# Spline weights ahead of the base product, a fourth normed tile on GpSimd, and another split of the last block

### What is the reference?

```python
h = silu(x_flat) @ W_base.T + b_base + sigmoid(x_flat[..., None] * bases).reshape(b, hw, 768) @ W_spline.T + b_spline
h = concatenate([h, txt], axis=1)                       # (4, 4608, 256)
h = h + attn(layernorm(h))                              # rmsnorm, q/k/v, linear attention, output rmsnorm
u = layernorm(h)
# lstm over the 4608 rows: gates = u @ W_ih.T + h_prev @ W_hh.T + biases
lstm_out = lstm(u, W_ih, W_hh, b_ih, b_hh)
g = argmax(lstm_out @ W_lin.T + b_lin, axis=-1)[..., None]
w = g * lstm_out
inc = cumsum(w, axis=1)
out = h + 2.0 * lstm_out + (inc - w) * fw_att + (inc[:, -1:] - inc) * bw_att
```

### What does the change do?

Start: the loads are put in another order, the `wba` scaling goes from GpSimd to ScalarE, the spline weights are split in two operations instead of three and all ahead of the image's parts, chunk 0 makes its spline products first and the `wba` product last, the bias sum goes ahead of the turning of chunk 0's rows, `wqkv` is scaled straight into its float16 half instead of in place first, ScalarE calls Tanh once early, and TensorE runs 16 extra products first. Blocks: two small operations and each block's fourth `wun` tile go to GpSimd. Output: of the last block, the doubled rows go to a PSUM bank, the share of the running sum with the total goes to ScalarE and another bank, VectorE has two operations instead of three, and TensorE runs 18 extra products ahead of the transpositions.

```diff
@@ sync, loads @@
+            sp.dma_start(gpre[:], g_pre).then_inc(wqkv_in, 16)
+            load_text(sp, CI)
             sp.dma_start(wba[:], w_base).then_inc(wba_in, 16)
...
+            sp.dma_start(wqkv32, w_qkv).then_inc(wqkv_in, 16)
@@ gpsimd @@
-            pool.wait_ge(wba_in, 16)
-            pool.tensor_scalar(wba[:], wba[:], 0.5 * W_SCALE, None, ALU.mult).then_inc(wba_ready, 1)
-            pool.wait_ge(wba_ready, 1)
             splines_low(0)
...
+                    pool.wait_ge(wstat_b, (j + 1) * WIDE)
+                    pool.tensor_scalar(wvar[:], wmean[:, :, 1], LN_EPS, None, ALU.add).then_inc(wvar_ready, 1)
+                    pool.tensor_scalar(wminus[j % 2][:], wmean[:, :, 0], -1.0, None, ALU.mult).then_inc(wminus_ready, 1)
                     pool.wait_ge(wvar_ready, j + 1)
...
                     pool.tensor_tensor(wshift[j % 2][:], wminus[j % 2][:], wrstd[j % 2][:], ALU.mult).then_inc(wshift_ready, 1)
+                    t = WIDE - 1
+                    pool.wait_ge(wshift_ready, j + 1)
+                    reach(pool, wT_psum, j - 1)
+                    pool.tensor_scalar(wun[j % 2][:, t, 0:E - 1], rows[:, j * WIDE + t, 0:E - 1], wrstd[j % 2][:, t:t + 1],
+                                       wshift[j % 2][:, t:t + 1], ALU.mult, ALU.add).then_inc(wun_pool, 1)
@@ scalar @@
+            act.wait_ge(consts, 3)
+            act.activation(first_tanh[:], ones[:, 0:1], ACT.Tanh)
             act.wait_ge(hbase_ready, 1)
             splines(0, -1)
+            act.wait_ge(wba_in, 16)
+            act.activation(wba[:], wba[:], ACT.Copy, scale=0.5 * W_SCALE).then_inc(wba_ready, 1)
             act.wait_ge(gpre_ready, 1)
+            act.wait_ge(wqkv_in, 2 * 16)
             for h in range(HALVES):
-                act.activation(wqkv32[:, h, :], wqkv32[:, h, :], ACT.Copy, scale=gpre[:, h:h + 1]).then_inc(wqkv_step, 1)
-            act.wait_ge(wqkv_step, HALVES)
-            act.activation(wqkv[:, 0], wqkv32, ACT.Copy).then_inc(wqkv_step, 1)
+                act.activation(wqkv[:, 0, h, :], wqkv32[:, h, :], ACT.Copy, scale=gpre[:, h:h + 1]).then_inc(wqkv_step, 1)
...
-                    for t in range(WIDE):
+                    for t in range(WIDE - 1):
                         act.activation(wun[j % 2][:, t, 0:E - 1], rows[:, j * WIDE + t, 0:E - 1], ACT.Identity,
@@ tensor, tokens(k, t) @@
+                if k == 0:
+                    products = [(j, h, wp, sp) for j in SPLINES for wp, sp in PARTS[:2] for h in range(HALVES)]
+                    products += [(j, h, *PARTS[2]) for j in SPLINES for h in range(HALVES)]
...
+                if k == 0:
+                    if t == 0:
+                        pe.wait_ge(silu_ready, 1)
+                        pe.wait_ge(wba_ready, 1)
+                    mm = base()
@@ tensor, order @@
+            for _ in range(16):
+                pe.matmul(p_v[:], ones16[:], ones16[:].unsqueeze(1).broadcast_to([P, 4, P]), start=True, stop=True)
+
...
-                if i >= 1:
+                if i >= 1 and k != 0:
                     turned_rows(i - 1)
                 if k == 0:
...
                     mm.then_inc(bias_psum, 1)
+                    turned_rows(i - 1)
@@ vector @@
-                dve.tensor_scalar(wsp32[:, j].rearrange(flat), wsp32[:, j].rearrange(flat), 0.5 * W_SCALE, None, ALU.mult)\
-                    .then_inc(wsp_step, 1)
-                dve.wait_ge(wsp_step, 2 * n + 1)
-                dve.tensor_copy(wsp[:, 0, j], wsp32[:, j]).then_inc(wsp_step, 1)
-                dve.wait_ge(wsp_step, 2 * n + 2)
-                dve.tensor_tensor(wsp[:, 1, j], wsp32[:, j], wsp[:, 0, j], ALU.subtract).then_inc(wsp_ready, 1)
+                dve.tensor_scalar(wsp[:, 0, j], wsp32[:, j], 0.5 * W_SCALE, None, ALU.mult).then_inc(wsp_step, 1)
+                dve.wait_ge(wsp_step, n + 1)
+                dve.scalar_tensor_tensor(wsp[:, 1, j], wsp32[:, j], 0.5 * W_SCALE, wsp[:, 0, j], ALU.mult, ALU.subtract)\
+                    .then_inc(wsp_ready, 1)
...
-            spline_weights(0)
+            for n in range(NB):
+                spline_weights(n)
             image_parts(0)
-            spline_weights(1)
-            spline_weights(2)
...
-                dve.tensor_scalar(wminus[j % 2][:], wmean[:, :, 0], -1.0, None, ALU.mult)
-                reach(dve, wrstd_ready, j)
-                dve.tensor_scalar(wvar[:], wmean[:, :, 1], LN_EPS, None, ALU.add).then_inc(wvar_ready, 1)
@@ scan_phase @@
+        p_incs, p_twice = p_logit[(N - 3) % AHEAD], p_logit[(N - 2) % AHEAD]
...
-                act.activation(sums[:, cols(n)], hid[:, 0, cols(n)], ACT.Copy, scale=2.0).then_inc(twice_ready, 1)
+                if n == N - 1:
+                    act.wait_ge(w_ready, N - 1)
+                act.activation(sums[:, cols(n)] if n < N - 1 else p_twice[:], hid[:, 0, cols(n)], ACT.Copy, scale=2.0)\
+                    .then_inc(twice_ready, 1)
...
             act.wait_ge(tot_ready, 1)
+            act.activation(p_incs[:], inc[:, cols(N - 1)], ACT.Identity, bias=totb[:, 0:1], scale=fmb[:, 0:1])\
+                .then_inc(last_step, 1)
...
+            spare(18, p_part[0])
             for m, n in enumerate(TURNS):
...
-            dve.scalar_tensor_tensor(sums[:, last], w[(N - 1) % AHEAD][:], nfw[:, 0:1], sums[:, last], ALU.mult, ALU.add)\
+            dve.scalar_tensor_tensor(sums[:, last], w[(N - 1) % AHEAD][:], nfw[:, 0:1], p_twice[:], ALU.mult, ALU.add)\
                 .then_inc(last_step, 1)
-            dve.wait_ge(last_step, 1)
-            dve.scalar_tensor_tensor(sums[:, last], inc[:, last], fmb[:, 0:1], sums[:, last], ALU.mult, ALU.add)\
-                .then_inc(last_step, 1)
-            dve.wait_ge(tot_ready, 1)
             dve.wait_ge(last_step, 2)
-            dve.tensor_scalar(sums[:, last], sums[:, last], totb[:, 0:1], None, ALU.add).then_inc(last_part, 1)
+            dve.tensor_tensor(sums[:, last], p_incs[:], sums[:, last], ALU.add).then_inc(last_part, 1)
```

More of the change, by code:

```diff
@@ L124, in token_phase @@
         first_sig = sb("first_sig", [P, 1])
+        first_tanh = sb("first_tanh", [P, 1])
         mem_e = sb("mem_e", [P, MEM])
@@ L275, in token_phase @@
         wun_ready = sem("wun_ready")
+        wun_pool = sem("wun_pool")
+        wminus_ready = sem("wminus_ready")
         wT_psum = sem("wT_psum")
@@ L318, in copied, with load_text @@
             return (eT_act if COPIES[n] == "s" else eT_dve), COPIES[:n + 1].count(COPIES[n])
+        def load_text(eng, c):
+            eng.dma_start(rows[:, tiles(c), :], txt[chunk(c - CI), :].rearrange("(t p) d -> p t d", p=P))\
+                .then_inc(txt_in[c - CI], 16)
         block = ctx.enter_context(nc.Block())
@@ L345, in _ @@
             load_x(1)
-            load_text(CI + 1)
+            load_text(sp, CI + 1)
             load_x(2)
@@ L352, in _ @@
             sp.dma_start(hh_bias[:], b_hh).then_inc(lstm_in, 16)
-            sp.wait_ge(wqkv_ready, 1)
+            sp.wait_ge(wqkv_ready, HALVES)
             sp.dma_start(gate_bias, b_ih).then_inc(lstm_in, 16)
@@ L474, in _ @@
                 if j >= 0:
+                    pool.wait_ge(wstat_b, (j + 1) * WIDE)
+                    pool.tensor_scalar(wvar[:], wmean[:, :, 1], LN_EPS, None, ALU.add).then_inc(wvar_ready, 1)
+                    pool.tensor_scalar(wminus[j % 2][:], wmean[:, :, 0], -1.0, None, ALU.mult).then_inc(wminus_ready, 1)
                     pool.wait_ge(wvar_ready, j + 1)
-                    reach(pool, wun_ready, (j - 1) * WIDE)
+                    reach(pool, wun_ready, (j - 1) * (WIDE - 1))
                     pool.tensor_tensor(wrstd[j % 2][:], wvar[:], root_expo[:], ALU.pow).then_inc(wrstd_ready, 1)
                     pool.wait_ge(wrstd_ready, j + 1)
+                    pool.wait_ge(wminus_ready, j + 1)
                     pool.tensor_tensor(wshift[j % 2][:], wminus[j % 2][:], wrstd[j % 2][:], ALU.mult).then_inc(wshift_ready, 1)
+                    t = WIDE - 1
[3 more added lines that the diff above has]
+                                       wshift[j % 2][:, t:t + 1], ALU.mult, ALU.add).then_inc(wun_pool, 1)
                 if j + 2 < N:
@@ L641, in tokens @@
                 out, tok = p_tok[k % 2][:, chunk(t, E)], chunk(t, P)
-                if t == 0:
+                if t == 0 and k > 0:
                     pe.wait_ge(silu_ready, k + 1)
[L644 to L647, removed]
@@ L648, in tokens, with base @@
-                for j, h, wp, sp in products:
[L649 to L655, removed]
+                def base():
+                    for h in range(HALVES):
+                        mm = pe.matmul(out, slu[k % 2][:, h, tok], wba[:, h, :], start=(h == 0 and k > 0),
+                                       stop=(h == HALVES - 1 and k == 0))
+                    return mm
@@ new lines, in tokens @@
+                if k > 0:
+                    base()
+                if k == 0:
+                    products = [(j, h, wp, sp) for j in SPLINES for wp, sp in PARTS[:2] for h in range(HALVES)]
```

(59 more changed lines are left out.)

### Where does the old version spend its time?

The page is one execution under the profiler, slowest core; times in us unless marked ns, Lnnn a source line. Parts: engine busy times, 40 slices in busy tenths (PEclk is TensorE's granted clock), DMA queues, the critical chain, the costliest instruction groups (busy, mean ns, idle before and its releaser), DMA issues.

```text
span 635.1 us, 23120 instructions; the slowest of 8 cores (631.2 to 635.1 us)
## 1 busy us (share of the span) xinstructions
PE 599.5 (94%) x9525; PEld 558.0 (88%) x9525; DVE 481.5 (76%) x1533; ACT 376.0 (59%) x1211; POOL 266.6 (42%) x430
## 2 busy tenths in 40 slices
PE   2999999999999899999999999999999999999964
PEld 1798888888878779999999999999999999999533
DVE  5689998888669977677767777767777767777896
ACT  4787888886459964555445544445444445444482
POOL 3579888887835422322222222222222222222291
PEclk9999999999999999999999999999999999999996
DMA  6611011100000000000000000000000000000005
GB/s 166 202 49 35 22 32 34 34 19 1 2 1 2 2 2 3 4 3 3 4 2 4 3 3 4 2 4 2 4 3 2 4 3 4 2 3 4 2 0 152
DMA packets 12396, 13.08 MB, mean 21 GB/s; under 512 B 1656, under 2 KB 11262, under 8 KB 12032
## 3 DMA queue, kind: packets, MB, share of 16 engines
q1 hardware_dynamic: 11232, 11.04, 6.2%
q10 hardware_dynamic: 1056, 0.52, 0.3%
HBM read 9.20 MB, written 2.36 MB: 18 GB/s over the span
## 4 chain that ended last, share of the span: by engine, by line
PE 57%; DVE 4%; issue 1%; ACT 0%; DVEq 0%
PE bank L1395 29%; PE bank L71 28%; DVE w L1546 1%; DVE sums L1574 1%; PE bank L1429 1%; DVE inc L1551 1%; DVE cpair L1492 0%; DVE cpair L1487 0%; DVE inc L1555 0%; ACT gi L1286 0%; DVE hop L1501 0%; DVE sums L1577 0%; DVE hop L1497 0%; DVEq L1589 0%; ACT tc L1294 0%
## 5 line engine op out<-in xcount | busy, mean ns | idle before, releaser
L1395 PE MATMUL bank<-hop,whh 128*128 128x72 f16 x5712 | 205.7, 198 | 1.0 <-DVE hop L1497 0.9
L1395 PEld LDWEIGHTS bank<-hop,whh 128*128 128x128 f16 x5712 | 200.6, 100 | 2.7 <-DVE hop L1497 2.1
L71 PE MATMUL bank<-xr_words,wih 128*128 128x216 f16 (+3 forms) x2016 | 200.8, 252 | 1.8 <-issue 1.0
L71 PEld LDWEIGHTS bank<-xr_words,wih 128*128 128x128 f16 x2016 | 174.8, 97 | 2.5 <-issue 2.4
L1286 ACT ACTIVATE gi<-bank 128x144 f32<-128x144 f32 x240 | 56.7, 288 | 150.4 <-PE bank L1395 149.3
L1487 DVE SCALAR_TENSOR_TENSOR cpair<-gi 128x72 f32<-128x72 f32 x240 | 50.0, 235 | 89.8 <-ACT gi L1286 89.8
L1168 POOL TENSOR_TENSOR hid<-fo,tc 128x72 f32<-128x72 f32 x128 | 48.4, 399 | 149.1 <-ACT tc L1294 149.1
L1492 DVE TENSOR_TENSOR_SCAN cpair<-fo,cpair 128x144 f32<-128x144 f32 x240 | 97.2, 447 | 0.0
L1168 POOL TENSOR_TENSOR warm_h<-fo,tc 128x72 f32<-128x72 f32 x112 | 41.4, 386 | 127.1 <-ACT tc L1294 127.1
L1294 ACT ACTIVATE tc<-cpair 128x72 f32<-128x72 f32 x240 | 64.4, 268 | 30.9 <-DVE cpair L1492 20.9
L1289 ACT ACTIVATE fo<-bank 128x144 f32<-128x144 f32 x240 | 73.4, 306 | 5.7
(11 more groups left out here) (170 smaller groups left out, 753.0 us busy)
## 6 DMA issues: line engine op xcount, KB each, us to landing
xc<-x SPq DMA_DIRECT2D x16, 256.0 KB, 2.8
out<-inc SPq DMA_DIRECT2D x7, 256.0 KB, 3.8
xr_words<-w_ih SPq DMA_DIRECT2D x1, 1024.0 KB
xr_words<-w_hh SPq DMA_DIRECT2D x1, 1024.0 KB, 7.1
wun_both<-w_spline SPq DMA_DIRECT2D x3, 256.0 KB, 5.4
rows<-txt SPq DMA_DIRECT2D x2, 256.0 KB, 7.5
ekT_both<-w_ih SPq DMA_DIRECT2D x1, 512.0 KB
out<-inc ACTq DMA_DIRECT2D x2, 256.0 KB, 4.4
```

The source lines that it names most:

```text
L71: return pe.matmul(gate_view(bank)[:, g, :, segs], wih[:, wp, kc, half * 4 + pair * 2 + g, :], xr[:, xp, kc, l0:l0 + GROUP, k0 + segs.star ...
L1395: last = pe.matmul(gates(s, half, m // 2)[:, m % 2, k, :], whh[:, part[0], kc, half * 4 + m, :], hop[:, par, part[1], kc, :], start=False, ...
```

### How long did it take before?

| what | value |
|---|---|
| time, median of 3 runs | 638.02 us (637.83 to 638.81) |
| time of the profiled execution | 637.45 us |
| its span on the slowest core | 635.1 us (631.2 to 635.1 over the cores) |
| TensorE busy | 599.5 us (94%) |
| VectorE, ScalarE, GpSimd busy | 481.5, 376.0, 266.6 us |
| DMA moved / output | 13.08 MB / 9 stores of 256 KB |

### What did the forecast say?

The prediction took three separate stretches, each paced by another engine, and summed 3.6 us for the start, 1.6 for the blocks and 4.2 for the output: 9.4 us less, 628.6 us, range 626.0 to 631.6.

### Faster or slower?

Faster: a run takes 1.2% less time than it did.

| | before | after |
|---|---|---|
| time, median of 4 runs each | 638.21 us (637.83 to 638.81) | 630.46 us (630.00 to 630.81) |
| ratio, 95% interval | | 0.9877 (0.986 to 0.9894) |
| profiled execution's own time | 637.45 us | 630.00 us |
| its span on the slowest core (all cores) | 635.1 us (631.2 to 635.1) | 628.1 us (625.1 to 628.1) |

Forecast was 628.6 us, in a range of 626.0 to 631.6.

A forecast was written before the change was run, and what follows sets the result against it.

The forecast's parts named there:

- Start: From launch to chunk 0's keys: splines first and weights in two operations start keys near 22 us, not 25.53; 3.6 us less.
- Blocks: Period of 4.73 us set by VectorE: 0.2 us less in each of seven periods, 0.4 at the last block; 1.6 us less.
- Output: Last block's sums and additions: first sum about 0.7 us instead of 4.65, additions end near 625.3, not 629.9; 4.2 us less.
- The stores: At the kernel's end: nine stores of 256 KB limit the end after the additions, leaving 4.2 us less.
- The first tile's products: In the start: the last of these products placed near 15 us instead of 18.4.
- the last block's fourth tile: In the blocks: this tile no longer queues on ScalarE, 0.4 us less.
- The prediction's way to the other side: GpSimd's tile delays VectorE about 1 us in each of nine blocks, start gains little: 640 us; slower given 0.02.

### Why the prediction held, and where its terms were off

The kernel became 7.8 us faster (638.21 to 630.46 us, ratio 0.9877 with 0.986 to 0.9894) because three unconnected stretches on the path each became shorter: timed alone against the kernel before, the output's part gave 3.9 us (ratio 0.9939), the start's 2.9 us (0.9955), the blocks' 1.8 us (0.9972). Their sum, 8.6 us, is within the interval of the whole. The main cause is in the output: VectorE's first sum of the last block waited while GpSimd used SBUF and took 4.65 or 4.66 us on four of the eight cores of the kernel before; it takes 0.72 us since one of its operands lies in PSUM. The forecast was 628.6 us, from 3.6 us for the start, 1.6 for the blocks and 4.2 for the output; it missed by 1.9 us. Each part timed alone is known to one or two us only, so the sizes are judged below by the profiles.

**Output, the largest part: right mechanism, wrong extent.** The prediction took VectorE's first sum of the last block, 4.65 us with two large operands in SBUF, as waiting for SBUF access that GpSimd held, and expected about 0.7 us with one operand in PSUM. It took 0.72 to 0.73 us on all eight cores. With that operand alone put back in SBUF, the changed kernel showed 4.66 or 4.67 us on three cores and 0.97 to 0.99 on the rest, and took 632.52 us (one execution). The failed step is that one core's row stood for all: in the kernel before, four cores of eight had 4.65 or 4.66 us and four 0.95 to 0.98. Both outcomes begin alike: VectorE starts some 0.85 us into a sum of GpSimd that takes 1.26 us, and GpSimd's next sum starts some 0.37 us after VectorE. In the short outcome VectorE gets in behind the running sum, and GpSimd's next one takes 0.45 us longer; in the long one VectorE also waits through the three sums that GpSimd has in a row behind it. The time is that of the slowest core, so the long draw shows in it: the output's part alone shortened the mean core by 2.5 us from `totb` on (17.54 to 15.05) and the time by 3.9.

The long wait is not the whole gain of this part. From `totb`, the small instruction ahead of these sums, to the first of the nine additions a core of the kernel before took 6.15 us with the long outcome and 4.18 with the short one; every core of the changed kernel takes 2.42. Even with the short outcome VectorE's second sum took 1.66 us beside GpSimd, against 0.75 after it, and the third followed; the changed kernel has two sums, of 0.72 and 0.69 us.

The Trainium skill states this in "SBUF — State Buffer", section "Who interferes with whom": an instruction of VectorE with two SBUF inputs contends with a GpSimd instruction that reads SBUF, and one with at most one SBUF input, outside the two-port modes, does not. This case agrees, with 0.72 us for one input and 0.95 to 4.67 us for two. By the page the shared port pair is an exclusive lock, and the order of issue decides who is blocked. The short outcome agrees with that: VectorE issued behind a running sum of GpSimd and ended 0.55 us after it. In the long outcome VectorE also came behind three sums of GpSimd that start after it in the profile, so there the measurement decides.

**The stores took back more than was foreseen.** The prediction let the additions end 4.6 us sooner and took 0.4 off for the stores: 4.2 us. By the profiles the last addition starts 3.76 us sooner after `totb` and the end comes 2.4 us sooner. The step that was mis-sized is the stores' own time, which runs from the first addition: from there to the end a core needs 12.38 us before and 12.71 after. So the end follows the first addition, which starts 2.74 us sooner; that the nine additions then follow each other faster (4.94 us from the first to the last, against 5.96) only adds to what is left to store. Why the stores took 0.33 us more I did not test; cores storing at the same time is a guess.

**The clock was not the point.** Without the 18 products ahead of the transpositions the kernel took 630.22 and 630.86 us, though by the profile its cores needed 0.6 us more from `totb` to the end (15.77 against 15.13); without the 16 first ones 629.75 to 631.02 us, median 630.27, against 630.46 with them. What each brings is too small to be told from nothing here.

**Start: 3.6 us forecast, 2.4 us on the mean of the cores, 2.9 us in the time alone.** Keys were to start near 22 us and did, at 21.72 on the mean. The failed step is again the row that was counted from: 25.53 us is the latest of eight cores of the kernel before, whose mean is 24.09. Between the slowest cores of the two executions the step was 2.7 us (25.53 to 22.79). The first tile's products were to end "near 15 us" and ended at 16.12 us on that slowest core (14.47 plus 1.65), 15.84 on the mean. There the third weight's split waited 0.72 us for its load, and two VectorE operations beside GpSimd's took 1.33 and 1.64 us where they take 0.43 and 0.68 elsewhere; the one of 1.64 us, VectorE's product for the SiLU part, is long on six cores of eight and was 0.68 us on all eight before: probably the same SBUF contention, which the change moved here by putting the weights and the low halves side by side. That is read from the trace, not tried. The rest of the argument held: the 151.3 us up to the attention's result stayed within 0.05 us, so the shift carried through.

**Blocks: 1.6 us forecast, 1.3 us in the stage and 1.8 in the time alone.** VectorE set the period, as foreseen. The forecast gave its two small instructions 0.2 us in each of seven periods and added 0.4 us for the last block's fourth tile (which is 1.8 by these figures, not 1.6). Measured, the period fell by 0.29 us, from 4.73 to 4.44, and the 0.4 us did not come: from the stage's start to the last aggregation the slowest cores took 44.25 and 42.95 us, and from there to the first gate 8.40 us both times. So the closeness of 1.6 and 1.8 is in part luck, the more so as 0.4 us of the 1.8 come from the LSTM stretch and stay unexplained.

The prediction's way to the other side was that GpSimd's tile would hold up VectorE's sums over `rows` by 1 us in each block (its 640 us does not follow from its own terms: 638.0 plus 9 less 4.2 is 642.8). It did not come: these sums kept their 0.48 us. But they were hardly put to the test, since the tile starts after they end (202.65 against 200.55 plus 1.63); it ran beside VectorE's low halves and statistics, which took 0.77 and 1.40 us as before. GpSimd's tile took 0.57 us, not the 1.09 taken from a mean: that mean hid a median of 0.56 and a longest of 2.32 us.

### What carries over to other kernels?

Before costing a wait on a shared resource from the slowest core, look at the same instruction on all cores: a race can be lost on some and won on others, and the time shows the loser. On the end of a path, move one operand of VectorE's two-operand work to PSUM while GpSimd runs a row of SBUF operations. When compute at the end is made faster, count the stores' own time from the first one on: what comes sooner is the first store, and a faster row of additions behind it gives nothing. Before counting a gain from a start time, too, look at that time on all cores: the slowest core's was 1.4 us above the mean here.

### What did the runs show of the hardware?

- Two executions of one instruction with the same neighbours took 0.95 or 4.65 us, by core. Four profiled kernels of eight cores each read both operands from SBUF: 18 times the sum took 0.95 to 0.99 us, 12 times 4.65 to 4.67, and once each 1.27 and 3.55. In all 32 it started beside a running sum of GpSimd and ended 0.55 or 0.56 us after the end of one: after the running one in the short cases and that of 1.27 us, after the last of GpSimd's row in the others. VectorE, when it is passed over, waits for the whole row and does not get in between.
- Nine stores of 256 KB took 12.1 to 13.2 us from the first addition to the end, on the mean of the cores of each profiled kernel, whether the additions took 4.9 or 6.0 us.
- A mean can be that of waits: GpSimd's in-place scaling of a 128x256 tile had a median of 0.56 us and a mean of 1.09 us.
- TensorE's first spline products took 0.25 us each without work ahead of them and 0.15 us with 6.1 us of products ahead, while the granted clock in the profile's rows was 1.00 there in both kernels.
